# Four graph layers on one core: messages of the attention layer on ScalarE with a lag of four groups, match-making moved ahead of the add, and 64-column matmuls gathered in two slots

### What is the reference?

```python
x = _layernorm(x + L0(x, edges, edge_attr_64))   # edge MLP, segment sum, graph norm
x = _layernorm(x + L1(x, edges))                 # attention: softmax over a node's edges
x = _layernorm(x + L2(x, src, dst, 3))           # degree-normalised sum of neighbours
x = _layernorm(x + L3(x, edges, edge_attr_16))   # edge linear, segment sum, linear, batch norm

# L1
s_i, s_j = x @ w_i, x @ w_j
e = leaky_relu(s_i[ei] + s_j[ej], 0.01)
ex = exp(e - segment_max(e, ei)[ei])
out = relu(segment_sum((ex / segment_sum(ex, ei)[ei])[:, None] * x[ej], ei))
# L2
agg = segment_sum((emb * inv_sqrt_out[:, None])[src], dst)
out = agg * inv_sqrt_in[:, None] * (1 + 1/2 + 1/3)
```

### What does the change do?

In the first and fourth layers VectorE's `search_next` (the next keys and matches) stands ahead of the window load and the `add`, where it stood behind them. In the attention layer the messages are made by ScalarE (one copy and eight scaled copies for each group) at the end of its step, where VectorE made them; `fac` has two buffers; the scatter runs three groups behind, where it ran two, the rescaling three and the add four. In the third layer the 64-column matmuls of a block, which were spread over its last seven slots, stand in the last two, and the 128-column ones in the eleven before.

```diff
-        LAGS = (1, 3)
+        LAGS = (1, 4)
...
+                            if ahead(i):
+                                lookup.search_next(dve, i, r)
                             if r == 0:
                                 windows.load(i)
                             if not (isinstance(n, int) and n == 0):
                                 add(n - 1, r)
-                            if ahead(i):
-                                lookup.search_next(dve, i, r)
...
-            fac = sb("fac", [D + 1, W], f32, ls)
+            fac = sb("fac", [D + 1, 2, W], f32, ls)
...
-                            if reached(n, 2):
-                                scatter(n - 2, (r - 2) % RING)
+                            if reached(n, 3):
+                                scatter(n - 3, (r - 3) % RING)
...
-                        def exps(n):
+                        def exps(n, r):
+                            q = r % 2
                             act.wait_ge(S["factor_in"], n + 1)
-                            need(act, S["scaled"], n)
-                            nc.scalar.activation(fac[:, :], drop[:, :], ACT.Exp).then_inc(S["factor_done"], 1)
+                            need(act, S["scaled"], n - 1)
+                            nc.scalar.activation(fac[:, q, :], drop[:, :], ACT.Exp).then_inc(S["factor_done"], 1)
                             act.wait_ge(S["exp_in"], n + 1)
                             need(act, S["msg_done"], n)
                             nc.scalar.activation(ex[:, :], ec[:, :], ACT.Exp).then_inc(S["exp_done"], 1)
+                            act.wait_ge(S["exp_done"], n + 1)
+                            need(act, S["scattered"], n - 1)
+                            nc.scalar.copy(msg[:, q, :, D], ex[:, :])
+                            for c in range(C):
+                                last = nc.scalar.activation(msg[:, q, c, 0:D], kept[:, r, c, 0:D], ACT.Copy, scale=ex[:, c:c + 1])
+                            last.then_inc(S["msg_done"], 1)
...
                             keep_rows(i, r)
-                            if reached(n, 2):
-                                exps(n - 2)
                             act.wait_ge(S["hot_done"], n + 1)
...
                             last.then_inc(S["hot_kept"], 1)
+                            if reached(n, 2):
+                                exps(n - 2, (r - 2) % RING)
...
-                        def messages(n, r, at):
+                        def rescale(n, q, at):
 
                             dve.wait_ge(S["factor_done"], n + 1)
                             need(dve, S["added"], n)
-                            nc.vector.tensor_tensor(node_sum[0:D + 1, at], node_sum[0:D + 1, at], fac[:, :],
+                            nc.vector.tensor_tensor(node_sum[0:D + 1, at], node_sum[0:D + 1, at], fac[:, q, :],
                                                     ALU.mult).then_inc(S["scaled"], 1)
-                            dve.wait_ge(S["exp_done"], n + 1)
-                            need(dve, S["scattered"], n - 1)
-                            nc.vector.tensor_copy(msg[:, r % 2, :, D], ex[:, :])
-                            nc.vector.tensor_tensor(msg[:, r % 2, :, 0:D], kept[:, r, :, 0:D], ex[:, :].unsqueeze(2).to_broadcast([P, C, D]),
-                                                    ALU.mult).then_inc(S["msg_done"], 1)
...
+                            if reached(n, 4):
+                                add(n - 4, windows.of(r, 4))
                             if reached(n, 3):
-                                add(n - 3, windows.of(r, 3))
+                                rescale(n - 3, (r - 3) % 2, windows.of(r, 3))
                             if reached(n, 2):
                                 exponents(n - 2, (r - 2) % RING)
-                                messages(n - 2, (r - 2) % RING, windows.of(r, 2))
...
-                        slots = [list(range(2 * NT * g // (BLK - 1), 2 * NT * (g + 1) // (BLK - 1))) for g in range(BLK - 1)]
+                        LONG = BLK - 3
+                        slots = [list(range(NT * g // LONG, NT * (g + 1) // LONG)) for g in range(LONG)]
+                        slots += [list(range(NT, NT + NT // 2 + 1)), list(range(NT + NT // 2 + 1, 2 * NT))]
```

More of the change, by code:

```diff
@@ L526, in __init__ @@
             def __init__(self, lag):
-                self.lag, self.count = lag, RING if lag == 1 else RING + 1
+                self.lag, self.count = lag, RING if lag == 1 else RING + lag - 2
             def load(self, i):
@@ L1074, in tail @@
                             spread_max(G - 1)
+                            scatter(G - 3, (G - 3) % RING)
+                            look_up(G - 1, 1)
                             scatter(G - 2, (G - 2) % RING)
-                            look_up(G - 1, 1)
                             scatter(G - 1, (G - 1) % RING)
@@ L1113, in step @@
                             last.then_inc(S["hot_kept"], 1)
+                            if reached(n, 2):
+                                exps(n - 2, (r - 2) % RING)
                         def tail():
-                            exps(G - 2)
-                            exps(G - 1)
+                            exps(G - 2, (G - 2) % RING)
+                            exps(G - 1, (G - 1) % RING)
                         over_groups(act, step, tail)
@@ L1121, in _ @@
                     def _(dve):
-                        windows = Windows(3)
+                        windows = Windows(4)
                         show_iota(dve, in_window)
@@ L1199, in step @@
                                 maxima(n - 1)
+                            if reached(n, 4):
+                                add(n - 4, windows.of(r, 4))
                             if reached(n, 3):
-                                add(n - 3, windows.of(r, 3))
+                                rescale(n - 3, (r - 3) % 2, windows.of(r, 3))
                             if reached(n, 2):
                                 exponents(n - 2, (r - 2) % RING)
-                                messages(n - 2, (r - 2) % RING, windows.of(r, 2))
                         def tail():
-                            add(G - 3, windows.of(0, 3))
                             scores(G - 2, windows.of(0, 2))
                             maxima(G - 1)
+                            add(G - 4, windows.of(0, 4))
+                            rescale(G - 3, (G - 3) % 2, windows.of(0, 3))
                             exponents(G - 2, (G - 2) % RING)
-                            messages(G - 2, (G - 2) % RING, windows.of(0, 2))
-                            add(G - 2, windows.of(1, 3))
                             scores(G - 1, windows.of(1, 2))
+                            add(G - 3, windows.of(1, 4))
+                            rescale(G - 2, (G - 2) % 2, windows.of(1, 3))
                             exponents(G - 1, (G - 1) % RING)
-                            messages(G - 1, (G - 1) % RING, windows.of(1, 2))
-                            add(G - 1, windows.of(2, 3))
+                            add(G - 2, windows.of(2, 4))
+                            rescale(G - 1, (G - 1) % 2, windows.of(2, 3))
+                            add(G - 1, windows.of(3, 4))
                         nc.vector.tensor_tensor(rows[:, 0], xn[:, :, :], over_tiles(vec["w_i"][:, :]), ALU.mult).then_inc(S["si_prod"], 1)
```

### What did one profiled run look like?

One profiled execution on the slowest core, in us unless ns is written; L12 is line 12 of the kernel. 1 busy time (PEld: TensorE's weight loads), 2 busy tenths in 40 slices (PEclk: granted clock), 3 DMA queues, 4 the chain that ended last, 5 costly groups with the idle time before them and its releaser, 6 DMA issues. The chain is left out here.

```text
span 7076.7 us, 161998 instructions
## 1 busy us (share of the span) xinstructions
PE 5771.4 (82%) x53590; PEld 4897.1 (69%) x53590; DVE 4472.4 (63%) x14253; ACT 2858.1 (40%) x7312; POOL 4511.6 (64%) x5026
## 2 busy tenths in 40 slices
PE   5888898889836666666666659999969999999996
PEld 4777777777736666666666647665558888888885
DVE  6555555555555555555555589987766666666666
ACT  4777767777723333333333336666500000000000
POOL 5777777777747777777777712222147776777673
PEclk8999999999966667766666679999979999999997
DMA  2222222222221111111111100000011111111111
GB/s 63 61 60 60 60 56 58 57 60 56 53 40 26 26 26 26 26 26 26 26 26 26 26 3 1 1 0 1 0 37 44 43 40 42 42 42 42 42 40 29
DMA packets 313540, 250.99 MB, mean 35 GB/s; under 512 B 181215, under 2 KB 207920, under 8 KB 313136
## 3 DMA queue, kind: packets, MB, share of 16 engines
q0 software_dynamic: 135168, 139.49, 11.1%
q1 hardware_dynamic: 178292, 110.49, 5.9%
HBM read 244.77 MB, written 4.86 MB: 35 GB/s over the span
## 5 line engine op out<-in xcount | busy, mean ns | idle before, releaser
L504 POOL DMA_INDIRECT xg<-table,idx x2848 | 2858.8, 1004 | 1090.2 <-issue 896.4
L504 POOL DMA_INDIRECT xg<-in_x,idx x1376 | 1402.6, 1019 | 475.0 <-issue 392.0
L625 PEld LDWEIGHTS wide<-split,match 128*128 128x128 bf16 x14112 | 1188.9, 101 | 607.9 <-DVE xg L644 325.0
L625 PE MATMUL wide<-split,match 128*128 128x192 bf16 x14112 | 1359.1, 253 | 301.3 <-DVE xg L644 247.4
L605 DVE TENSOR_SCALAR match<-tile_key 128x512 bf16<-128x512 bf16 (+1 forms) x4716 | 1272.7, 335 | 25.6 <-DVE tile_key L595 22.0
L1047 PE MATMUL bank<-hot,msg 128*65 128x80 f32 x3136 | 469.7, 343 | 638.6 <-DVE msg L1171 638.6
L625 PE MATMUL bank<-split,match 128*128 128x192 bf16 x9408 | 938.3, 252 | 0.0
L1047 PEld LDWEIGHTS bank<-hot,msg 128*65 128x65 f32 x3136 | 423.2, 229 | 668.1 <-DVE msg L1171 668.1
L625 PEld LDWEIGHTS bank<-split,match 128*128 128x128 bf16 x9408 | 821.9, 101 | 4.8
L1545 ACT ACTIVATE msg<-msg 128x512 f32<-128x512 f32 x196 | 123.4, 630 | 1672.5 <-DVE msg L1582 1672.5
L1344 ACT CAST counts<-bank 128x400 bf16<-128x400 f32 (+3 forms) x784 | 595.2, 763 | 384.5 <-PE bank L1299 383.4
(11 more groups left out here) (266 smaller groups left out, 8652.1 us busy)
## 6 DMA issues: line engine op xcount, KB each, us to landing
attr<-in_edge_attr SPq DMA_DIRECT2D x196, 256.0 KB
xg<-table,idx POOLq DMA_INDIRECT x2848
xg<-in_x,idx POOLq DMA_INDIRECT x1376
src_b<-in_src_looked_up SPq DMA_DIRECT2D x49, 384.0 KB
src_b<-in_src_looked_up SPq DMA_DIRECT2D x49, 256.0 KB
attr<-in_edge_attr SPq DMA_DIRECT2D x196, 64.0 KB
idx<-in_src SPq DMA_DIRECT2D x588, 4.0 KB
si_all<-si_row SPq DMA_DIRECT2D x1, 3136.0 KB, 11.4
```

Of the source, the lines that this page charges most:

```text
L504: nc.gpsimd.indirect_dma_start(xg[:, r, c, 0:D + (layer == 1)], None, table[layer][:, :], bass.IndirectOffsetOnAxis(ap=idx[:, r, c:c + 1], ...
L625: last = nc.tensor.matmul(self.at[c], self.match[:, j % 2, t - PIECES[j][0], c * P:(c + 1) * P], self.split[:, t].rearrange("p k d -> p (k ...
```

### How fast was the old version?

| what | value |
|---|---|
| median of three runs | 7095.3 us (7089.22 to 7096.09) |
| profiled execution | 7078.48 us, span 7076.7 us, mean granted TensorE clock 0.865 |
| busy share of the span | TensorE 82%, VectorE 63%, ScalarE 40%, GpSimd 64% |

### Faster or slower?

Run time went down by 5.4%.

The changed kernel takes 6707.13 us (6705.15 to 6708.6, four runs) against 7095.05 us: a ratio of 0.9455, 95% interval 0.9438 to 0.9471, 388 us less.

| stretch | before, us | after, us | difference | counted in the forecast |
|---|---|---|---|---|
| first layer, first gather to last | 1872.2 | 1758.5 | -113.7 | -139 |
| from there to the attention layer's first gather | 101.7 | 90.8 | -10.9 | |
| attention layer, first gather to last | 2043.5 | 1960.9 | -82.6 | 0 |
| from there, with the third layer, to the fourth's first gather | 1119.8 | 1099.4 | -20.4 | -20 |
| fourth layer, first gather to last | 1784.6 | 1640.2 | -144.4 | -105 |

The account below looks back on a forecast made before the run. Once TensorE's waits go, GpSimd's gathers bound the first layer, TensorE's about 34 us a round the fourth; gathers already bound the attention layer. 139 + 105 + 20 = 264 us less gives 6830 us, range 6740 to 6950.

Parts of the forecast that it names:

- The main cause of the gain: First and fourth layers: keys and matches made in VectorE's idle time end TensorE's wait once a round; counted 139 and 105 us.
- The next limit in the first layer: First layer: GpSimd's 28 gathers bound a round at 35.2 us against 38.1 before; 2.9 us of 48 rounds, 139 us.
- The fourth layer's term: Fourth layer: round of 36.4 us, TensorE without the wait about 34, gathers 32.8; 48 times 2.2 us, 105 us.
- about 34: Fourth layer: microseconds a round that TensorE was said to need without its wait.
- The attention layer's term: Attention layer: shorter VectorE work and a lag of four groups can't speed up GpSimd; counted 0 us.
- GpSimd never waits for data: Attention layer: 461.1 us of gathers and 140.8 us of issue were said to fill the 600 us.
- The third layer's 20 us: Third layer: two slots keep about a third of weight loads' 92.4 us idle; half the stretch VectorE-bound; 20 us gained.
- a cost of 5: Attention layer: the longer tail may cost 5 us.
- The strongest way to slower: ScalarE's messages pace the attention layer, one microsecond for each of 196 groups, other layers gain nothing: about 7290 us; slower 0.03.

### Why was the prediction right in direction and too small?

The forecast was 6830 us, in a range of 6740 to 6950; measured were 6707 us. What it missed most is the attention layer, counted as 0 and measured as 83 us less: with these 83 us back the kernel would stand near 6790 (an estimate, 6707 + 83), inside the range. The fourth layer missed by another 39 us.

**The main cause of the gain was named: keys and matches made ahead of the add.** Before, TensorE waited 3.20 us a round in the first layer and 2.02 in the fourth for VectorE to sum the looked-up rows, since VectorE had first idled for the scatter and then made keys and matches. After it these waits are gone, the two layers' gathers take 113.7 and 144.4 us less, and 11 us go between the first two layers: 269 of the 373 us between the two traces. With keys and matches put back behind the add in the last group of each round alone, the kernel took 6881.5 us, 2.5% of the time before worse, and the wait was back at 3.2 and 2.1 us a round.

**A second way in which this move pays was not named: gathers that are held for a shorter time.** A gather takes GpSimd 0.94 us, and longer if it meets certain work of VectorE. Of the 113.7 and 144.4 us, 63.1 and 42.4 are shorter gathers (a mean gather of the first layer took 1019 ns and takes 974) and not shorter idle time between them. With keys and matches put back behind the add in the other three groups of a round, the kernel took 6811.2 us, 1.6% of the time before worse: GpSimd waited for nothing but its issue, but its gathers in the two layers took 42 and 57 us longer in sum. In the first layer most of the long gathers end at one distance, 0.82 us, behind the end of a match, one of the comparisons by which VectorE prepares the lookup (295 of 358 over 1.0 us before the change; of 993 under 0.96 us, two do). That the matches hold them is read from the traces; no run changed the matches alone.

**The next limit in the first layer was right, its size a little off.** It was taken as 28 gathers of 0.95 + 0.31 us, 35.2 us a round. After the change GpSimd waits for nothing but issue there, and a gather starts every 1.274 us on average, which makes 35.7 us: the gathers still held make the mean one 0.97 us and not 0.95. Counted were 139 us, measured 114, or 125 with the gap behind the layer.

**The fourth layer's term was too small: 105 us counted, 144 measured.** The step that failed took TensorE's need without the wait as "about 34" us a round. That was its busy time, about 565 us of 600 in 16.45 rounds, and it contained matmuls slowed behind the wait: the granted clock was 0.97 and 0.96 in that layer and is 1.00 after, where TensorE is busy for 600 of 600 us at 33.2 us a round (470 gathers in 600 us, 26 a round). Over the whole kernel a lookup matmul of the kind that follows the wait took 253 ns on average before and 246 after. So the wait cost itself and the pace of what followed it. The gathers, counted as 32.8 us a round, come next: they fill the 600 us with 457.4 us and 143.3 of issue, and GpSimd waits for nothing else, so TensorE needs no more than their 33.2.

**The attention layer's term was wrong: 0 counted, 83 measured, 87 with the drain.** The step that failed was that "GpSimd never waits for data", so that shorter work on VectorE "can't speed that up". The gathers did follow each other without a visible wait, but one in eight was longer: a gather that starts while VectorE multiplies two tensors from SBUF is held to the multiply's end, and this shows as busy time of the gather. The 191 gathers over 1.2 us took 86 us more than at the 0.943 us of the others; after the change there is one. With ScalarE making the messages and nothing else changed, there was also one. Two such multiplies added to the changed kernel made the layer's gathers 160 us longer; the same two multiplies with one input in PSUM changed them by less than 1 us. The Trainium skill states, on the page SBUF — State Buffer, section "Who interferes with whom", that a VectorE instruction with two SBUF inputs contends with a GpSimd instruction that reads SBUF; these runs agree for a gather, whose list of indices lies in SBUF: 194 gathers over 1.2 us against one.

**The new order behind the gathers, which was given no worth, was needed too.** With the messages moved to ScalarE, and the lags and the place of its exponents as before, one gather was over 1.2 us, but the engines behind the gathers needed 10.3 us a group against 10.0 for the gathers, and the layer ended 77 us behind the last one, where it was 42: it gained 32 us of the 87. Whether the longer lag or the later place of the exponents lifts this second limit, no run takes apart. With everything changed but the messages, which stayed on VectorE, the layer gained 41 us; 37.5 of them came from gathers held for a shorter time, as the multiply met them at another moment.

**The third layer's 20 us came out at some 16, partly from other places than it says.** The stretch of 20.4 us less contains 4.0 of the attention layer's drain, the time from its last gather to the clearing of the sums (42.2 us before, 38.2 after), for which the forecast had allowed a cost of 5. The weight loads' idle time on issue fell from 92.4 to 29.3 us in 800 us, as counted. The blocks of the four widths changed by +0.68, -0.07, -0.82 and -0.94 us (from 11.61, 14.73, 19.61 and 21.23 us, first add of a block to the next): the narrow ones, bound by VectorE, got slower by the two long slots, and the wide ones, bound by TensorE, gained. This was read from the two traces; no run took this part alone.

**The strongest way to slower didn't come.** ScalarE did take the messages without setting the pace, as long as the longer lag and the later place in its step went with it: with the change ScalarE waits for the gather's landing in this layer, 228 us of 600.

### What carries over to other kernels?

Where a queue of gathers sets the pace, read the spread of their durations and not the mean: a gather that is longer than the others at one place of each group may be held, and what VectorE runs at that moment is the first thing to look at. Work that another engine waits for once a round belongs into the idle time ahead of a wait, if it needs nothing of what is waited for. When one limit is lifted, count the next one from rows that the first limit hasn't slowed, and look behind the last transfer too: a chain that is 3% slower than the gathers shows only there.

### What was not expected of the hardware?

- A gather was held only if it started inside the multiply or just ahead of it. In the attention layer of the kernel before, gathers that started from 0.25 us behind to 0.03 us ahead of the multiply's start grew by 0.31 to 0.59 us, to a common end 0.82 us behind the multiply's; three that started 0.12 us ahead took their 0.94 us.
- Between two multiplies issued back to back the held gather did not get in: the one shown took 1.64 us, and all 193 that started inside a pair ended 0.81 to 0.83 us behind the pair.
- VectorE did not pay: the 128x512 multiply took 681 ns on average in the kernel before and in the added pairs that read both inputs from SBUF, and 678 ns in the pairs that read one from PSUM.
